# Context attention on one core: pipelined batches, maxima as rows of Q, zero-padded value operands, sums by ones

### What does this kernel compute?

```python
logits = einsum('bhqd,bhkd->bhqk', qh, kh) * scale     # 16 heads of 8 features, 256 x 256 per head
logits = logits + mask                                 # or where(mask == 0, -1e20, logits)
attn   = softmax(logits, axis=-1)
out    = einsum('bhqk,bhkd->bhqd', attn, vh)           # heads joined to 128 features
x      = x + out @ wo + bo
```

### Which lines change?

- The scores of pass A get no mask on TensorE. VectorE adds it while it takes the maximum (`tensor_tensor_reduce`, two of 256 columns for each head), or, where no mask but a key bias exists, takes the plain maximum as before.
- The negated maxima, in three bf16 parts made by GpSimd, are transposed, copied by ScalarE and moved by DMA into three further rows of Q; K has ones there. The scores of pass B then come with the maxima subtracted, with no products of their own.
- The values lie in a buffer `VZ` cleared to zero by GpSimd during the layer norm ahead, with 8 value columns in each 32, so that four heads' products of 32 columns accumulate over four groups of heads into one layout of all 128 channels. The sums of the weights are formed in the same way, with shifted columns of ones. There are no placement products; the output weights' rows are loaded in the new channel order.
- Four sets of Q and K (two before), four of weights; loops over batches are unrolled; the causal attention computes only the three quarters of scores and values that are not hidden.

```diff
-            NMP = bankA[0][:, 0:S // 2].bitcast(BF16)
+            NMP = bankT[:, S:S + S // 2].bitcast(BF16)
...
+                def place_max(n):
+                    sp.wait_ge(nm_kept, n + 1)
+                    for x in range(2):
+                        rows = slice(64 * x + KR, 64 * x + KB)
+                        sp.dma_start(QS[rows, n % NP, :, :], NMT[3 * NG * x:3 * NG * (x + 1), n % 2, :]).then_inc(m_placed, 16)
...
+                def pass_a(n, i):
+                    g, x = i // 2, i % 2
+                    if i == 0:
+                        pe.wait_ge(stacked[n % NP], 16 * LOADS * (n // NP + 1))
+                    if 16 * n + i >= 2:
+                        pe.wait_ge(a_max, 16 * n + i - 1)
+                    r = slice(64 * x, 64 * x + KR)
+                    for t in range(2):
+                        keys = P if A.causal and t == 0 else S
+                        mm = nc.tensor.matmul(bankA[x][:, t * S:t * S + keys], QS[r, n % NP, g, t * P:(t + 1) * P], KS[r, n % NP, g, 0:keys], start=True, stop=True, skip_group_check=True)
+                    mm.then_inc(a_ready, 1)
...
-                    for x in range(2):
-                        for k in range(NM):
-                            mm = nc.tensor.matmul(bankA[x][:, :], C.identb[:, :], A.masks[k][0](n), start=False, stop=(k == NM - 1), skip_group_check=True)
...
+                def pass_b(n, sl):
+                    if sl == 0:
+                        pe.wait_ge(m_placed, 32 * (n + 1))
+                    if 8 * n + sl >= 2:
+                        pe.wait_ge(p_ready, 8 * n + sl - 1)
...
-                    for t in range(2):
-                        for x in range(2):
-                            r = slice(64 * x, 64 * x + 48)
-                            mm = nc.tensor.matmul(bank[:, x, t * S:(t + 1) * S], sel[r, 2 * sl + x, :], NMT[r, p, :], start=False, stop=True, skip_group_check=True)
...
-                    for kt in range(2):
-                        for x in range(2):
-                            h = 2 * sl + x
-                            out = bankO[VW * (h % 4):VW * (h % 4 + 1), (h // 4 % 2) * S:(h // 4 % 2 + 1) * S]
-                            mm = nc.tensor.matmul(out, VB[:, p, kt, h, :], PT[:, sl % 2, x, kt, :], start=(kt == 0), stop=(kt == 1), skip_group_check=True)
...
+                def values(n, q):
+                    pe.wait_ge(p_ready, 8 * n + 2 * q + 2)
+                    if q == 0 and n >= 1:
+                        pe.wait_ge(o_normed, n)
+                    for sums in range(2):
+                        for kt in range(2):
+                            q0 = P if A.causal and kt == 1 else 0
+                            for j in range(4):
+                                left = C.VZ[:, 2 * n + kt, P * q + 32 * j:P * q + 32 * j + 32] if sums == 0 else ones[:, 24 - HD * q:56 - HD * q]
+                                out = bankO[32 * j:32 * j + 32, sums * S + q0:(sums + 1) * S]
+                                mm = nc.tensor.matmul(out, left, PT[:, (2 * q + j // 2) % 4, j % 2, kt * S:(kt + 1) * S - q0], start=(sums == 0 and kt == 0 and q == 0), stop=(q == 3 and kt == 1), skip_group_check=True)
...
-                            mm = nc.tensor.matmul(bankT[:, k * S:(k + 1) * S], place[:, 2 * half + g, k, :], OH[:, half, g, :], start=(half == k == g == 0), stop=(half == g == 1), skip_group_check=True)
...
+                for n in BATCHES:
+                    values(n - 1, 2)
+                    pass_a(n + 1, 5)
+                    pass_a(n + 1, 6)
+                    values(n - 1, 3)
+                    pass_a(n + 1, 7)
+                    pass_b(n, 0)
+                    pass_a(n + 1, 8)
+                    pass_a(n + 1, 9)
+                    pass_b(n, 1)
+                    pass_a(n + 1, 10)
+                    pass_b(n, 2)
+                    pass_a(n + 1, 11)
+                    pass_b(n, 3)
+                    pass_a(n + 1, 12)
+                    pass_a(n + 1, 13)
+                    values(n, 0)
+                    pass_a(n + 1, 14)
+                    pass_b(n, 4)
+                    project(n - 1)
+                    pass_a(n + 1, 15)
+                    pass_b(n, 5)
+                    pass_a(n + 2, 0)
+                    values(n, 1)
+                    pass_a(n + 2, 1)
+                    pass_b(n, 6)
+                    pass_a(n + 2, 2)
+                    pass_b(n, 7)
+                    pass_a(n + 2, 3)
+                    turn_max(n + 1)
+                    pass_a(n + 2, 4)
...
+                    if A.seen is None:
+                        last = nc.vector.tensor_reduce(mx[:, n % 2, :, x, g], bankA[x].rearrange("p (t k) -> p t k", t=2), AX.X, ALU.max)
+                    else:
+                        for t in range(2):
+                            keys = P if A.causal and t == 0 else S
+                            last = nc.vector.tensor_tensor_reduce(seen[:, x, t, 0:keys], bankA[x][:, t * S:t * S + keys], A.seen(n)[:, t, 0:keys], 1.0, -3e38, ALU.add, ALU.max, accum_out=mx[:, n % 2, t, x, g:g + 1])
```

More of the change, by code:

```diff
@@ L89, in load_inputs, with layer_norm @@
     run_stage(nc, ["loaded", "turned", "kept"], body)
-def layer_norm(nc, C, HT, gain=None, shift=None, src=None):
+def layer_norm(nc, C, HT, gain=None, shift=None, src=None, clear=None):
     src = C.XT if src is None else src
@@ L797, in attend @@
     LOADS = 4 * sum(n for _, n, _, _ in STACK) + (2 if A.key_mask is not None else 0)
[L798 to L803, removed]
+    NP = 4
+    SETS = 2 if A.key_mask is not None else 1
+    SPAN = P + S if A.causal else 2 * S
@@ L818, in body @@
+            seen = sb("seen", [P, 2, 2, S])
+            neg, nr = sb("neg", [P, 2, 2, NG]), sb("nr", [P, 2, 2, NG])
+            nm = sb("nm", [P, 2, 2, 3, NG], BF16)
+            NMT = sb("NMT", [6 * NG, 2, S], BF16)
+            PT = sb("PT", [P, 4, 2, 2 * S])
+            ones = sb("sum_cols", [P, 56])
+            rec, oT = sb("rec", [P, S]), sb("oT", [P, S])
             block = s.enter_context(nc.Block())
@@ L822, in body @@
             bankO, bankT = C.ps[6], C.ps[7]
-            NMP = bankA[0][:, 0:S // 2].bitcast(BF16)
+            NMP = bankT[:, S:S + S // 2].bitcast(BF16)
+            known = lambda n: 0 <= n < B
+            BATCHES = range(-3, B + 3)
             @block.sync
             def _(sp):
[L827 to L842, removed]
-                    if A.key_mask is not None:
[L844 to L854, removed]
@@ new lines, in load @@
+                def load(n):
+                    p = n % NP
+                    parts = lambda w: C.qk_parts[w, :, :, n * S:(n + 1) * S].rearrange("k (g x d) t -> x k d g t", x=2, d=HD)
+                    sp.wait_ge(ones_set, SETS * (p + 1))
+                    sp.wait_ge(half_set, SETS * (p + 1))
+                    if n >= NP:
+                        sp.wait_ge(b_ready, 8 * (n - NP) + 8)
+                    for s0, count, qp, kp in STACK:
+                        for x in range(2):
+                            for k in range(count):
+                                rows = slice(64 * x + HD * (s0 + k), 64 * x + HD * (s0 + k + 1))
+                                sp.dma_start(QS[rows, p, :, :], parts(0)[x][qp]).then_inc(stacked[p], 16)
+                                sp.dma_start(KS[rows, p, :, :], parts(1)[x][kp + k]).then_inc(stacked[p], 16)
+                    if A.key_mask is not None:
+                        for x in range(2):
+                            sp.dma_start(KS[64 * x + ROWS:64 * x + ROWS + 1, p, :, :], A.key_mask(n)).then_inc(stacked[p], 16)
@@ new lines, in place_max @@
+                def place_max(n):
+                    sp.wait_ge(nm_kept, n + 1)
+                    for x in range(2):
+                        rows = slice(64 * x + KR, 64 * x + KB)
+                        sp.dma_start(QS[rows, n % NP, :, :], NMT[3 * NG * x:3 * NG * (x + 1), n % 2, :]).then_inc(m_placed, 16)
+                load(0)
+                load(1)
+                place_max(0)
+                load(2)
+                for n in range(B):
+                    if n + 3 < B:
+                        load(n + 3)
+                    if n + 1 < B:
+                        place_max(n + 1)
@@ new lines, in _, with turn_max, project @@
+            @block.tensor
+            def _(pe):
+                def pass_a(n, i):
+                    if not known(n):
+                        return
+                    g, x = i // 2, i % 2
[8 more added lines that the diff above has]
+                    mm.then_inc(a_ready, 1)
+                def turn_max(n):
+                    if not known(n):
+                        return
+                    pe.wait_ge(nm_ready, n + 1)
+                    if n >= 1:
+                        pe.wait_ge(nm_kept, n)
+                    if n >= 2:
+                        pe.wait_ge(added, n - 1)
+                    for t in range(2):
```

(164 more changed lines are left out.)

361 lines of the change are left out of this document (109 added, 252 removed).

### What did one profiled run look like?

The page is one execution under the profiler, slowest core; times in us unless marked ns, Lnnn a source line. Parts: engine busy times, 40 slices in busy tenths (PEclk is TensorE's granted clock), DMA queues, the critical chain, the costliest instruction groups (busy, mean ns, idle before and its releaser), DMA issues. The chain is left out here.

```text
span 4724.8 us, 71694 instructions
## 1 busy us (share of the span) xinstructions
PE 3782.6 (80%) x22866; PEld 2297.9 (49%) x22866; DVE 2910.2 (62%) x7820; ACT 2276.9 (48%) x5144; POOL 1339.6 (28%) x913
## 2 busy tenths in 40 slices
PE   4952992377899699789969988996998499939978
PEld 3730330133577377557737755773775134313445
DVE  4456448654787588678758867875886433364433
ACT  1011331133687488568738866884886222223321
POOL 0000000000564366256526634652663000000000
PEclk6555996688899899999989999998999799969989
DMA  0001100110000000000000000000000100011000
GB/s 19 0 5 63 30 15 5 43 35 24 21 5 5 26 5 5 21 8 5 5 25 5 4 22 8 5 5 25 4 5 3 46 22 20 7 50 30 17 27 9
DMA packets 134485, 80.46 MB, mean 17 GB/s; under 512 B 57834, under 2 KB 125304, under 8 KB 134140
## 3 DMA queue, kind: packets, MB, share of 16 engines
q1 hardware_dynamic: 134140, 76.22, 5.6%
HBM read 56.12 MB, written 13.64 MB: 15 GB/s over the span
## 5 line engine op out<-in xcount | busy, mean ns | idle before, releaser
L1642 PE MATMUL psum<-Wqkv,xs 128*128 128x512 f32 x1152 | 634.5, 639 | 97.2 <-DVE xs L1757 64.9
L994 DVE TENSOR_REDUCE mx<-psum 128x2 f32<-128x512 f32 x512 | 332.9, 688 | 520.4 <-PE psum L891 427.0
L1865 POOL TENSOR_TENSOR t<-qk,TB 128x512 f32<-128x512 f32 x384 | 568.2, 1501 | 58.1 <-ACT sqk L1892 58.1
L1815 DVE CUSTOM_DVE_ANT_0 sml<-psum,win,nrq 128x160 f32<-128x160 f32 (+1 forms) x1536 | 471.6, 363 | 179.9 <-PE psum L1666 177.4
L1944 ACT ACTIVATE el<-sml,nml 128x160 f32<-128x160 f32 (+1 forms) x1536 | 510.0, 408 | 51.3 <-DVE nml L1815 49.6
L1062 ACT ACTIVATE PT<-psum 128x1024 f32<-128x1024 f32 x256 | 261.6, 1024 | 491.4 <-PE psum L913 491.3
L1870 POOL TENSOR_TENSOR t<-t,t 128x1024 f32<-128x1024 f32 x192 | 458.2, 2386 | 16.2 <-DVE t L1767 1.2
L1688 PEld LDWEIGHTS psum<-VV,pO 128*128 128x128 f32 x3072 | 379.2, 192 | 57.2 <-issue 37.3
L1688 PE MATMUL psum<-VV,pO 128*128 128x65 f32 x3072 | 389.1, 270 | 6.6 <-ACT pO L1959 6.1
L1873 POOL TENSOR_TENSOR t<-t,rt 128x512 f32<-128x512 f32 x192 | 205.7, 1072 | 659.7 <-DVE rt L1780 659.2
L145 POOL TENSOR_TENSOR xc<-xc,y 128x512 f32<-128x512 f32 x64 | 92.6, 1467 | 934.3 <-ACT y L159 934.3
(11 more groups left out here) (473 smaller groups left out, 7121.4 us busy)
## 6 DMA issues: line engine op xcount, KB each, us to landing
qk_parts<-parts SPq DMA_DIRECT2D x24, 512.0 KB, 2.6
QS<-qk_parts SPq DMA_DIRECT2D x768, 16.0 KB
KS<-qk_parts SPq DMA_DIRECT2D x768, 16.0 KB
Wqkv<-in_L_ffn_Wqkv_dram SPq DMA_DIRECT2D x18, 512.0 KB, 4.5
VP<-VV SPq DMA_DIRECT2D x192, 32.5 KB, 1.9
Wo<-in_L_ffn_Wo_dram SPq DMA_DIRECT2D x6, 512.0 KB, 6.3
mi<-in_mask_Bx1xSxS_ik_dram SPq DMA_DIRECT2D x1, 2048.0 KB
place<-in_head_places_dram SPq DMA_DIRECT2D x4, 512.0 KB, 4.4
```

The costliest lines, as they stand in the source:

```text
L994: nc.vector.tensor_reduce(mx[:, :, h], bankA[h % 2][:, :].rearrange("p (t k) -> p t k", t=2), AX.X, ALU.max).then_inc(a_max, 1)
L1642: nc.tensor.matmul(F[:, :], xs[:, u // 2 % 2, u % 2 * P:(u % 2 + 1) * P], Wqkv[:, w:w + CH], start=True, stop=True).then_inc(p_full, 1)
L1815: last = nc.vector.tensor_tensor_reduce(sm[:, c % 2, k, 0:W], SC[c % 2][:, hh, x * W:(x + 1) * W], win[:, u % 2, 0, KW - W:KW], nrq8[:, u ...
L1865: nc.gpsimd.tensor_tensor(t2[:, :, H, d * H2:(d + 1) * H2], qk[:, :, H, (1 - d) * H2:(2 - d) * H2], TB[:, u % 2, :, d * H2:(d + 1) * H2].u ...
```

### How fast was the old version?

| what | value |
| --- | --- |
| time, median of 3 runs | 4734.22 us (4730.59 to 4735.69) |
| the profiled execution's own time | 4726.6 us |
| its span in the profile | 4724.8 us |
| granted TensorE clock, mean share of full speed | 0.876 |
| TensorE products busy | 3782.6 us (80%), 22866 instructions |
| VectorE busy | 2910.2 us (62%) |
| ScalarE busy | 2276.9 us (48%) |
| GpSimd busy | 1339.6 us (28%) |

### What was predicted before the run?

TensorE was taken to set the pace in the attention stages; net savings of 4, 1, 10 and about 9 us a batch, 24 us times eight batches, 192 us, less about 20 us given back, led to 4562 us, range 4480 to 4655 us.

### Did it help?

The edit saved 5.9% of the run time.

The kernel with the change took 4451.0 us (median of 4 runs, 4450.45 to 4451.55), the kernel before on the same chip 4732.4 us: ratio 0.9407, 95% interval 0.9391 to 0.9423, 281 us faster. The profiled execution's own span went from 4724.8 to 4448.6 us, 276 us less.

A forecast was written before the change was run, and what follows sets the result against it.

The forecast's parts named there:

- the rival that the longer lookahead, the four buffers and the unrolled loops made the gain: Attention stages, set up for the experiments: TensorE has slack and the removed products did not make the gain; no chance given.
- That TensorE bounds these stages: Attention stages: TensorE sets the pace, with VectorE idle 77.2 us and ScalarE 82.9 us in the first stage.
- The price of the doubled value products: Attention stages: sums by ones are products of their own, so 64 more instructions a batch cost TensorE about 6 us.
- The price of the masks: First pass: masks leave TensorE at 0.25 us each, saving 4.0 us a batch with one part, 11.9 us with three.
- The price of the spread maxima: Attention stages: the 32 products that spread the maxima go, 0.10 us each, saving TensorE 3.1 us a batch.
- The placement's 3.8 us: Attention stages: the products placing the heads go, saving TensorE twice 1.9 us a batch.
- VectorE with the masks: Attention stages: 32 add-and-maximum instructions a batch near 414 ns, 13 us, 16 us with normalising; fits under TensorE.
- The waits: Attention stages: two score banks and a fixed order leave waits, say 1 to 2 us a batch; 2.5 charged in the third.
- The ends of the calls: Attention stages' starts: a longer path for the maxima and the cleared value buffer give back about 20 us.

### Why the forecast had the direction right and the gain too small

The main cause of the 281 us: in the attention stages, the second in part excepted, TensorE set the pace, and the change took products off it whose successors are almost free. Two measurements show the part that was taken off: the changed kernel with the masks of the first and third stage back on TensorE (those of pass A, the scores from which the maxima are taken) took 4584.6 us, 134 us more than 4451.0 us, and with products of the number and form of the spread maxima and the placement put back it took 4584.8 us, again 134 us more. Neither is an exact undoing of its part, so the two need not add up to 281 us, but they leave little room for the rival that the longer lookahead, the four buffers and the unrolled loops made the gain. These were not run by themselves, and neither was the causal stage's skipped quarter. A third measurement shows why the additions are cheap: with the doubled value products ordered so that they alternate between two column groups, instead of rotating over four, the kernel took 4546.8 us, 96 us more.

**That TensorE bounds these stages: right, except in the second.** Before, it was busy in all 160 us of the first stage's stretch of 500 to 660 us. After, it is busy for 139.3 of 140 us in the third stage and for 110.0 of 120 us in the first. In the second stage, before, TensorE was busy for only 82.0 of the 100 us from 1000 us on, and 14.1 of the other 18 us it waited for the transfers that load Q and K. After, with four sets of Q and K instead of two, TensorE has no such wait from 930 to 1050 us. That stage gained 3.5 us a batch where 1 us was forecast; how much of it the four sets brought no run separates.

**The price of the doubled value products: wrong, and this step put the time outside the range.** The prediction took the rate of the old order, 16 instructions in about 1.5 us, for the new ones too, and charged 6 us a batch for 64 more. Measured by busy time, the 64 of before cost 7.8 us a batch and the 128 of after 8.7 us, so 0.9 us; by the distance between starts 7.4 and 7.5 us. The old order alternated between two groups of 32 output columns; the new one goes round four. In the changed kernel's timeline 16 of them take 0.89 us, 0.056 us each. Ordered by pairs of groups, 32 of them took 2.75 us, 0.086 us each, near the old rate: the first 8, with two groups at work, took 0.11 us each, and the middle 16, where products of both pairs started in turn, 0.056 us each. A full-width product of the same length took 0.22 us (16 in 3.56 us). So in these runs the time of one falls with the number of column groups at work. The Trainium skill, "TensorE: Matmul & The Clock Gate", section "Part 3: Packing small matmuls — row/col tiling", says that matmuls at different tile positions of the array run at the same time; the traces agree, with 0.22 us at full width, 0.11 us with two groups and 0.056 us with four. The Trainium skill, on the same page, section "The mechanism", says that matmuls start in program order; the two-group run differs, as values of the second pair of heads start at 549.37 us between sums of the first pair, all of which the kernel issues ahead of them. With the two-group order the change takes 4546.8 us, 15 us from the forecast of 4562 us. The term alone is (6 - 0.9) x 32 batches = 163 us; the forecast is off by 111 us, so the other misses below took some 50 us back.

**The rotation as a gain of its own: real, but only in part to be had without the rest.** The kernel before with its value products issued in four-group order, and four buffers of weights for that, took 4662.6 us, 67 us less. In its second stage only 4.3 us came of it, with TensorE idle for 22.9 of 100 us there, 12.1 of them waiting for loads of Q and K, and a granted clock of 0.76.

**The price of the masks: right.** 11.9 us a batch in the third stage and 4.0 us in the first were forecast for one pass; putting them back cost 11.0 and 4.3 us.

**The price of the spread maxima: too high.** 0.10 us each was a group's busy time divided by its count, with the latency of each run's end in it. In the sequence four such products lengthen a slice (two heads) of the first stage by 0.22 us, 0.055 us each, 1.8 us a batch instead of 3.1 us. In the third stage, which has no idle time to absorb anything, they cost less still: with both put back it grew by 4.5 us a batch. The placement's 3.8 us was near: 16 instructions of its form took 3.56 us. This miss went against the first one.

**VectorE with the masks: overestimated, without harm.** For the 32 add-and-maximum instructions of a batch 414 ns each were forecast, 13 us. The timeline of VectorE in the changed kernel shows how the instruction and the reading of its accumulator follow each other:

```profile
551.24 0.42 DVE L1001 CUSTOM_DVE_ANT_0 seen<-psum,MQ 128x256 f32<-128x256 f32 x1
551.58 0.08 DVE L1001 DVE_READ_ACCUMULATOR2_ANT mx<- 128x1 f32 x1
551.58 0.42 DVE L1001 CUSTOM_DVE_ANT_0 seen<-psum,MQ 128x256 f32<-128x256 f32 x1
```

One starts every 0.345 us, so a head's two cost 0.69 us, as much as the plain maximum over 512 columns (688 ns) did. The mask on VectorE costs nothing there: 11 us a batch with it and 11 us without.

**The waits: about the size forecast, except in the second and third stages, but the piece that makes them was not named.** It was forecast that two score banks and a fixed order leave waits of 1 to 2.5 us a batch. TensorE is idle for 10.0 of 120 us in the first stage, 1.66 us a batch, and for 0.7 of 140 us in the third, where 2.5 us a batch were forecast; in the second, without masks, it is 20.1 of 120 us, about 3 us a batch. The trace puts these waits down to the maxima, but the longest of each batch, 1.66 us in the first stage and 2.11 us in the second, lasts while VectorE computes a reciprocal of 256 columns (1.75 us) and normalises (0.43 us) between two maxima. The kernel before had the reciprocal in two halves of 0.95 us, apart from each other. In the second stage the granted clock of TensorE was 0.50 for 5.5 us behind that wait. What splitting the reciprocal again would give was not run.

**The ends of the calls: wrong in sign, small.** 20 us were to be given back. In fact the four calls' starts became 24 us shorter in all and their ends 10 us; the preparation ahead of them became 17 us longer. One part of that is the clearing of the value buffer on GpSimd. Its timeline in the layer norm of the second stage, first before, then after:

```profile
864.55 2.49 POOL L145 TENSOR_TENSOR xc<-xc,y 128x512 f32<-128x512 f32 x2 [26.04 <-ACT y L159]
```

```profile
806.23 7.35 POOL L144 MEMSET VZ<- 128x8704 f32 x1 [18.25 <-POOLq L57]
820.48 2.48 POOL L147 TENSOR_TENSOR xc<-xc,y 128x512 f32<-128x512 f32 x2 [6.90 <-issue]
```

The layer norm's first products start at 857.7 us before and at 806.3 us after. The multiplication on GpSimd thus begins 6.9 us into it before and 14.2 us after: it waits for the memset of 7.35 us and for another 6.9 us in which the trace names no reason. In the first stage it is the same, 7.0 us; in the third and the causal one the multiplication begins 2.2 and 1.2 us behind the memset, when its input comes.

### What carries over to other kernels?

When a change reorders products with 32 output columns, price the new order by how many column groups are at work at a time, not by the rate of the old order: one rate from the old trace, carried over, was worth more here than the 111 us by which the forecast missed. Price a product by the distance between starts in the timeline and not by a group's busy time over its count, which for short runs can be twice as much. A mask that TensorE adds by a product with the identity can move to VectorE's maximum at no cost there, if VectorE has to read those scores anyway. Where a trace says that an engine waited for a maximum, look at what VectorE did just before it: here it was a reciprocal.

### What did the runs show of the hardware that was not expected?

- An add of a mask and a maximum over 256 columns from PSUM, with its result in an accumulator, repeats every 0.345 us; two of them cost what one maximum over 512 columns costs, 0.69 us.
- Instructions of 128 x 32 weights and 256 columns took 0.11 us each with two column groups at work and 0.056 us with four, where a full-width one took 0.22 us. Products of different column groups started in turn even where the kernel issued one pair's whole run ahead of the other's.
- Four products of 48 rows that alternate between the two halves of partition rows lengthen a slice by only 0.22 us, though a group of four is busy for 0.4 us.
- In the second stage TensorE's granted clock is 0.82 of full speed in the kernel after (930 to 1050 us, busy for 99.9 of 120 us), while in the third, busy throughout, it is 1.00. In the kernel before with four-group products, where it was busy for 77.1 of 100 us in the second stage, the clock was 0.76. These are means over a stretch that lie between the two levels, 1.2 and 2.4 GHz: in the kernel after the clock was 0.50 from 964.5 to 970 us, behind an idle time of 2.11 us, and 1.00 from 971 to 984 us. Behind five of the six waits of 1.66 us in the first stage it stayed at 1.00; behind the one that ends at 508.42 us it fell (0.84 from 509 to 520 us).
- After the GpSimd memset of 7.35 us the next GpSimd instruction begins 6.9 to 7.0 us later in the first and second stages, although its input is there, and 2.2 and 1.2 us later in the other two.
